# Queries and keys of a causal attention from one product per group, with copies across partitions

### What is the reference?

```python
qkv = jnp.einsum('bnd,ed->bne', layernorm(x), w_qkv)        # x (2, 2048, 128), w_qkv (192, 128)
q, k, v = jnp.split(qkv, 3, axis=-1)                         # 64 features each
sim = jnp.einsum('bid,bjd->bij', q, k) * 64 ** -0.5          # causal mask, softmax over j
x = x + jnp.einsum('bnd,od->bno', softmax(sim) @ v, w_out) + b_out
# then: top 2 of 8 experts for each token of layernorm(x)
h = gelu(x2n @ w1[e] + b1[e]); y = h @ w2[e] + b2[e]         # w1 (8, 128, 512), w2 (8, 512, 128)
x = x + sum(weight * y)
```

### What was edited?

One product per group has the query weights and the key weights side by side: its output has the queries on partitions 0 to 63 and the keys on 64 to 127. ScalarE writes four copies of 64 partitions each from it: rounded queries to the lower and to the upper half of `q_hi`, rounded keys to the upper half of `k_hl` and to the lower half of `k_h1`. VectorE writes the keys' remainder to the lower half of `k_hl` and the queries' remainder to `q_lo`. The stages QP and KP become one, QK, with one bank and one place in the order.

```diff
-    READERS = {"XT": "a", "QP": "av", "KP": "av", "VP": "a", "MX": "v", "MR": "a",
+    READERS = {"XT": "a", "QK": "av", "VP": "a", "MX": "v", "MR": "a",
-    ACT_LATE = {"XT": 0.2, "QP": 0.04, "KP": 0.21, "VP": 0.2, "MR": 0.04, "X2T": 0.2, "RT": 0.25}
-    DVE_LATE = {"QP": 0.2, "KP": 0.64, "MX": 0.35, ...
+    ACT_LATE = {"XT": 0.2, "QK": 0.1, "VP": 0.2, "MR": 0.04, "X2T": 0.2, "RT": 0.25}
+    DVE_LATE = {"QK": 0.7, "MX": 0.35, ...
-        gaps = [0, XT_GAP + PACE, PACE, PACE, PACE + MX_GAP] + [PACE] * (len(parts) - 1)
-        parts = [("XT", 0), ("QP", 0), ("KP", 0), ("VP", 0)] + parts
+        gaps = [0, XT_GAP + PACE, PACE, PACE + MX_GAP] + [PACE] * (len(parts) - 1)
+        parts = [("XT", 0), ("QK", 0), ("VP", 0)] + parts
...
-                    for i in range(2):
-                        sp.dma_start(wq_dup[i * DH:(i + 1) * DH, :], w_qkv[0:DH, :]).then_inc(wqkv_in, 16)
-                        sp.dma_start(wk_dup[i * DH:(i + 1) * DH, :], w_qkv[DH:2 * DH, :]).then_inc(wqkv_in, 16)
+                    sp.dma_start(wqk[:, :], w_qkv[0:2 * DH, :]).then_inc(wqkv_in, 16)
...
-            a.activation(wqT[:, :], st[0][:, 0:P], copy).then_inc(wT_copied, 1)
-            a.activation(wkT[:, :], st[0][:, P:2 * P], copy).then_inc(wT_copied, 1)
+            a.activation(wqkT[:, :], st[0][:, 0:P], copy).then_inc(wT_copied, 1)
...
-                elif stage == "QP":
+                elif stage == "QK":
 
                     if G >= QR:
                         act.wait_ge(scores_ready, FIRST_STEP[G - QR + 1])
-                    a.activation(q_hi[:, G % QR], ps[:, :], copy).then_inc(bank_act, 1)
-                elif stage == "KP":
-
+                    a.activation(q_hi[0:DH, G % QR], ps[0:DH, :], copy)
                     if G >= KR:
                         act.wait_ge(scores_ready, FIRST_STEP[GB])
-                    a.activation(k_hl[:, keys_of(G)], ps[:, :], copy).then_inc(k_hi_ready, 1)
-                    a.activation(k_h1[0:DH, keys_of(G)], ps[0:DH, :], copy).then_inc(bank_act, 1)
+                    a.activation(k_hl[DH:P, keys_of(G)], ps[DH:P, :], copy)
+                    a.activation(k_h1[0:DH, keys_of(G)], ps[DH:P, :], copy).then_inc(k_hi_ready, 1)
+                    a.activation(q_hi[DH:P, G % QR], ps[0:DH, :], copy).then_inc(bank_act, 1)
...
-                elif stage == "QP":
-
+                elif stage == "QK":
+
+                    dve.wait_ge(k_hi_ready, G + 1)
+                    if G >= KR:
+                        dve.wait_ge(scores_ready, FIRST_STEP[GB])
+                    v.tensor_tensor(k_hl[0:DH, keys_of(G)], ps[DH:P, :], k_hl[DH:P, keys_of(G)].bitcast(f32),
+                                    ALU.subtract)
                     dve.wait_ge(bank_act, ACT_READS[item(stage, G) - 1])
                     if G >= QR:
                         dve.wait_ge(scores_ready, FIRST_STEP[G - QR + 1])
                     v.tensor_tensor(q_lo[0:DH, G % QR], ps[0:DH, :], q_hi[0:DH, G % QR].bitcast(f32),
-                                    ALU.subtract).then_inc(bank_dve, 1)
-                elif stage == "KP":
-                    dve.wait_ge(k_hi_ready, G + 1)
-                    v.tensor_tensor(k_hl[DH:P, keys_of(G)], ps[DH:P, :], k_hl[DH:P, keys_of(G)].bitcast(f32),
                                     ALU.subtract).then_inc(bank_dve, 1)
...
-            pe.wait_ge(wqkv_in, 96)
+            pe.wait_ge(wqkv_in, 48)
-            t_.transpose(st[0][:, 0:P], wq_dup[:, :], ident[:, :])
-            t_.transpose(st[0][:, P:2 * P], wk_dup[:, :], ident[:, :])
+            t_.transpose(st[0][:, 0:P], wqk[:, :], ident[:, :])
...
-                elif stage in ("QP", "KP"):
-                    if stage == "QP":
-                        pe.wait_ge(wT_copied, N_WEIGHTS)
-                        pe.wait_ge(bank_act, ACT_READS[item("XT", G) - 1])
-                    t_.matmul(ps[:, :], (wqT if stage == "QP" else wkT)[:, :], xT[:, r], start=True,
-                              stop=True).then_inc(bank_full, 1)
+                elif stage == "QK":
+                    pe.wait_ge(wT_copied, N_WEIGHTS)
+                    pe.wait_ge(bank_act, ACT_READS[item("XT", G) - 1])
+                    t_.matmul(ps[:, :], wqkT[:, :], xT[:, r], start=True, stop=True).then_inc(bank_full, 1)
```

More of the change, by code:

```diff
@@ L50, in preln_attention_moe @@
     FAR = 1 << 20
-    N_FILLS, N_CONSTS, N_WEIGHTS = 20, 10, 5
+    N_FILLS, N_CONSTS, N_WEIGHTS = 20, 10, 4
     XR, HR, WR = 4, 4, 4
@@ L85, in preln_attention_moe @@
     EARLIEST = -1.2
-    ACT_LATE = {"XT": 0.2, "QP": 0.04, "KP": 0.21, "VP": 0.2, "MR": 0.04, "X2T": 0.2, "RT": 0.25}
-    DVE_LATE = {"QP": 0.2, "KP": 0.64, "MX": 0.35, "MR": 0.32, "OP": 0.32, "LG": 0.32, "RT": 0.27,
+    ACT_LATE = {"XT": 0.2, "QK": 0.1, "VP": 0.2, "MR": 0.04, "X2T": 0.2, "RT": 0.25}
+    DVE_LATE = {"QK": 0.7, "MX": 0.35, "MR": 0.32, "OP": 0.32, "LG": 0.32, "RT": 0.27,
                 "RK": 0.32, "LN1": 0.32, "NORM1": 0.32, "LN2": 0.1, "NORM2": 0.32, "C1": 0.32, "CN": 0.32, "B": 0.9}
@@ L172, in preln_attention_moe @@
         incl = sb("incl", [P, E, E])
-        wq_dup, wk_dup, wv_ = sb("wq_dup", [P, D]), sb("wk_dup", [P, D]), sb("wv_", [DH, D])
+        wqk, wv_ = sb("wqk", [P, D]), sb("wv_", [DH, D])
         wo_ = sb("wo_", [P, DH])
-        wqT, wkT, wvT = sb("wqT", [D, P]), sb("wkT", [D, P]), sb("wvT", [D, DH])
+        wqkT, wvT = sb("wqkT", [D, P]), sb("wvT", [D, DH])
         wo_aug = sb("wo_aug", [DH + 1, D + 1])
@@ L934, in _ @@
                     if n == (0, 0):
-                        pe.wait_ge(bank_act, ACT_READS[item("QP", G) - 1])
-                        pe.wait_ge(bank_dve, DVE_READS[item("KP", G) - 1])
+                        pe.wait_ge(bank_act, ACT_READS[item("QK", G) - 1])
+                        pe.wait_ge(bank_dve, DVE_READS[item("QK", G) - 1])
                     ins = t_.matmul(ps[:, 0:width], q_hi[:, G % QR, t * P:(t + 1) * P], k_hl[:, k0:k0 + width],
@@ L952, in _ @@
                         pe.wait_ge(bank_act, ACT_READS[item("MR", G) - 1])
-                        pe.wait_ge(bank_dve, DVE_READS[item("QP", G) - 1])
+                        pe.wait_ge(bank_dve, DVE_READS[item("QK", G) - 1])
                     wait_count(pe, probs_ready, s - BR + 1)
```

### Where does the old version spend its time?

The page is one execution under the profiler, slowest core; times in us unless marked ns, Lnnn a source line. Parts: engine busy times, 40 slices in busy tenths (PEclk is TensorE's granted clock), DMA queues, the critical chain, the costliest instruction groups (busy, mean ns, idle before and its releaser), DMA issues.

```text
span 381.2 us, 7823 instructions
## 1 busy us (share of the span) xinstructions
PE 318.6 (84%) x2110; PEld 245.5 (64%) x2110; DVE 237.0 (62%) x908; ACT 163.7 (43%) x443; POOL 162.6 (43%) x191
## 2 busy tenths in 40 slices
PE   2977889979888998999974896998989999999700
PEld 1544546555544655655533896997989999999700
DVE  6744767877744784874664474577646656666553
ACT  2234335335443344434422535344545556666400
POOL 5200111656607111727561683577545554555500
PEclk9989999999999999999998999899999999999965
DMA  4990000000001000101012122122342222222679
GB/s 114 316 315 2 0 0 3 29 31 28 29 2 49 7 2 2 43 14 42 31 35 63 50 67 69 49 67 80 94 111 63 71 67 71 62 78 73 177 199 292
DMA packets 39035, 27.62 MB, mean 72 GB/s; under 512 B 4703, under 2 KB 35778, under 8 KB 38994
## 3 DMA queue, kind: packets, MB, share of 16 engines
q1 hardware_dynamic: 30450, 16.56, 16.4%
q0 software_dynamic: 4320, 8.47, 6.6%
q10 hardware_dynamic: 4224, 2.10, 1.8%
HBM read 15.95 MB, written 11.61 MB: 72 GB/s over the span
## 4 chain that ended last, share of the span: by engine, by line
PE 65%; DVE 11%; issue 7%; DMA 5%; POOL 3%; ACT 3%; SPq 3%; DVEq 0%; POOLq 0%; ACTq 0%
PE pv L904 15%; PE st L891 14%; PE pv L868 10%; PE wk L922 5%; PE wk L937 4%; PE st L960 3%; PE st L961 3%; PE st L878 2%; POOL dispatched_rows L454 2%; DMA xn<-expert_results 2%; DMA expert_results<-y_ring,xg 2%; PE wk L987 1%; DVE stats L573 1%; PE wk L976 1%; PE wk L916 1%
## 5 line engine op out<-in xcount | busy, mean ns | idle before, releaser
L547 ACT ACTIVATE hT<-st,b1T 128x128 f32<-128x128 f32 x284 | 81.3, 367 | 65.5 <-PE st L891 65.2
L463 POOL DMA_INDIRECT expert_results<-y_ring,xg x71 | 70.1, 987 | 60.2 <-DVE y_ring L607 53.2
L454 POOL DMA_INDIRECT dispatched_rows<-rows,slot x64 | 63.4, 990 | 56.2 <-DVE slot L746 39.7
L891 PE MATMUL st<-xgT,w_st 128*128 128x128 f32 x568 | 76.7, 279 | 2.8 <-ACT hT L547 1.6
L904 PE MATMUL pv<-w_sb,hT 128*128 x568 | 76.8, 279 | 0.0
L891 PEld LDWEIGHTS st<-xgT,w_st 128*128 128x128 f32 x568 | 70.6, 195 | 3.3 <-DVE w_st L597 3.1
L868 PE MATMUL pv<-prob,V 128*65 128x512 f32 (+3 forms) x160 | 72.4, 534 | 0.0
L514 ACT ACTIVATE prob<-st 128x512 f32<-128x512 f32 (+1 forms) x80 | 42.6, 532 | 69.2 <-PE st L961 40.0
L904 PEld LDWEIGHTS pv<-w_sb,hT 128*128 128x128 f32 x568 | 69.7, 194 | 1.2 <-issue 0.3
L651 DVE TENSOR_REDUCE mpart<-wk 128x1 f32<-128x512 f32 (+2 forms) x80 | 46.1, 605 | 14.9 <-PE wk L940 8.4
L604 DVE TENSOR_TENSOR y_ring<-pv,b_all 128x128 f32<-128x128 f32 x71 | 20.6, 290 | 39.2 <-PE pv L904 39.0
(11 more groups left out here) (161 smaller groups left out, 361.6 us busy)
## 6 DMA issues: line engine op xcount, KB each, us to landing
xg<-dispatched_rows SPq DMA_DIRECT2D x71, 65.0 KB
w_sb<-in_L_ffn_w_dram SPq DMA_DIRECT2D x16, 256.0 KB, 6.0
xs_<-in_L_attn_x_dram SPq DMA_DIRECT2D x8, 256.0 KB, 4.6
out_dram<-xs_ ACTq DMA_DIRECT2D x8, 256.0 KB, 4.9
expert_results<-y_ring,xg POOLq DMA_INDIRECT x71
dispatched_rows<-rows,slot POOLq DMA_INDIRECT x64
xn<-expert_results SPq DMA_DIRECT2D x4, 256.0 KB, 4.9
rows<-expert_results SPq DMA_DIRECT2D x4, 256.0 KB, 5.2
```

Source lines behind the costliest of these rows:

```text
L454: g.indirect_dma_start(out=disp, out_offset=bass.IndirectOffsetOnAxis(ap=slot[:, r, k, n:n + 1], axis=0), in_=rows[:, r, n, k, :], in_offs ...
L463: g.indirect_dma_start(out=ys, out_offset=bass.IndirectOffsetOnAxis(ap=goes_to[:, n % UN], axis=0), in_=y[:, n % UN, :], in_offset=None, b ...
L547: ins = a.activation(hT[:, k % HR, c * P:(c + 1) * P], h_ps[half][:, i * P:(i + 1) * P], ACT.Gelu, bias=b1T[:, bass.ds(e * FC + c, 1)])
L891: ins = t_.matmul(h_ps[half][:, i * P:(i + 1) * P], w1_st[:, k % WR, c * P:(c + 1) * P], xgT[:, k % XR], start=True, stop=True)
```

### How long did it take before?

| what | value |
|---|---|
| median of 3 runs | 380.35 us (379.75 to 388.91) |
| the profiled execution's own time | 382.95 us |
| its span in the trace | 381.2 us |
| PE busy | 318.6 us, 84% |
| PEld busy | 245.5 us, 64% |
| DVE busy | 237.0 us, 62% |
| ACT busy | 163.7 us, 43% |
| POOL busy | 162.6 us, 43% |
| share of L922 (both products) in the chain that ended last | 5% |

### Did it help?

The kernel now needs 3.5% more time.

| what | before | after |
|---|---|---|
| median | 381.62 us (4 runs) | 395.55 us (4 runs, 393.49 to 397.36) |
| ratio | | 1.035, 95% interval 1.030 to 1.041 |
| profiled execution's own time, its span | 382.95, 381.2 us | 393.49, 391.7 us |
| PE busy | 318.6 us | 322.9 us |
| DVE busy | 237.0 us | 236.7 us |

The kernel is slower by 3.5%. The spans differ by 10.5 us, and the last exponential of the attention starts 10.75 us later: the whole difference lies in the attention stage, and the expert stage behind it takes what it took.

A forecast was written before the change was run, and what follows sets the result against it. TensorE was taken to bound the attention stage, whose pace sets the end. From 380.35 us, less 8.8 for products and 0.2 at the start, plus 4.5 for waiting and queue shifts, came 375.9 us, range 371 to 381 us.

The forecast's parts named there:

- What binds before the change: Attention stage, up to about 200 us: TensorE bounds the kernel, busy 45.67 and 42.85 of 50 us; the end follows.
- The products removed, up to 8.8 us: Attention stage: one 512-column product fewer per group, eight in all; 3.6 us in the first two groups, 5.2 us later.
- 0.5 us per group comes back as waiting, 4 us in all: Attention stage: later operands, a longer-held bank and late exponentials cost TensorE 0.5 us per group, given its slack and other work.
- The clock was priced at 1.00 throughout: Attention stage: TensorE's granted clock was read as 1.00 in the two 50 us windows before the change.
- The strongest way to the other side: Attention stage: copies stop exponentials and TensorE 2.1 us in eight groups, 17 us against 8.8; about 388 us; over 2% slower 0.07.

### Why was the prediction wrong?

**The main cause.** The change put a block of four copies on ScalarE and two remainders on VectorE, 3.3 us from the first copy to the last remainder, and in four of seven groups this block stands ahead of the previous group's row maxima in VectorE's order. In one of them the partial maxima were ready at 33.3 us, and the reduction that finishes them ran at 39.04 us. TensorE, which had the maxima next in its own order, sat idle for 3.54 and 3.53 us in two groups and for 2.14 us in a third, and each time the granted clock fell to the lower of its two levels, 1.2 GHz instead of 2.4: the windows over two of these places show a mean of 0.76 and 0.73 where the kernel before had 1.00. The kernel took 394.31 us, and with the one reduction of 0.14 us moved ahead of the remainders on VectorE alone it took 381.45 us on the same chip. By ratio to the kernel before, that is 1.035 against 0.997.

**What binds before the change: held.** In the kernel before TensorE was busy 86 and 91% of the two stretches from 50 to 150 us, the expert stage behind kept its length, and the end moved with the attention stage: 10.75 us at its last exponential, 10.5 us in the span.

**The products removed, up to 8.8 us: sized as a bound, and hardly collected.** The product is gone, but in the first group, where it saves 1.7 us, the copies and remainders behind it take that back in full: the first score product starts at 16.18 us against 15.98 us. With the maxima moved ahead on VectorE alone, the last exponential of one trace started 4.5 us earlier than that of the kernel before (193.28 against 197.74 us), and the times differ by 0.3%, with an interval that holds zero. The best that these runs show for this form is about half of the 8.8 us, and that in single traces only.

**The step that failed: "0.5 us per group comes back as waiting, 4 us in all".** The forecast looked for the wait among the group's own scores and the exponentials behind ScalarE's block. What waited was the previous group's maxima, a different piece of work that shares only VectorE's order with the block. The diff hinted at it: two stages with their own nominal delays on VectorE (0.2 and 0.64) became one with 0.7. The maxima (0.32 in the same list) stood between the two in five of the seven groups; of these they fell behind the whole block in three and ahead of it in two. The block was mis-sized as well: put at 2.8 us from the product's end to the first score product, it measured 3.5 us in the first group (12.72 to 16.18 us), since the copies start 0.60 to 0.62 us apart and not 0.5, and the two remainders of 0.69 us run one after the other. In place of 4 us the change gave back all of its saving and some 14 us more.

**The clock was priced at 1.00 throughout.** The forecast read it so in the rows before and kept it. With TensorE's gaps filled by repeated products, and the maxima just as late (39.13 against 39.33 us), the windows were at 1.00 again and the kernel took 1.001 of the kernel before (0.995 to 1.007) instead of 1.035. So most of the loss, 3.4% of the time, went with the low clock: the waits themselves were about paid for by the product that was removed. TensorE's busy time agrees: it rose from 318.6 to 322.9 us although up to 8.8 us of products were gone, so what was left took up to 13 us longer (an estimate from these figures), while its time without work, span less busy time, rose by only 6.2 us. The Trainium skill, page "TensorE: Matmul & The Clock Gate", section "Why this matters for your kernels", warns that idle gaps between bursts of matmuls drop the throughput in the middle of a kernel; by that rule the two longest waits should cost more than their length, and the traces agree: after the wait of 3.54 us the values' product took 1.91 us, after none or one of 1.77 us it took 1.05 us. The length of a wait alone does not settle it. The wait of 2.14 us was followed by a low clock too (mean 0.66 from 116 to 121 us), and so were waits of 1.07 and 1.56 us before score products (mean 0.51 from 65.9 to 69.4 and from 144.4 to 147.9 us). The kernel before stayed at 1.00 through a wait of 2.38 us, and with only the maxima of three groups moved the same wait, 2.37 us, came with a low clock from 76.7 to 83.5 us.

**The strongest way to the other side was the wrong one.** It had ScalarE's block stop the exponentials and with them TensorE for 2.1 us in all eight groups, to 388 us. With the maxima ahead of the product in every engine's order, the block was as long and stood in every group, with one place less per group in the banks' rotation as in the kernel after, and the kernel took 382.86 us against 385.4 us. The block by itself costs no more than the product saves. Nor does the order by itself: the kernel before, with the maxima behind the keys in three groups, took 387.09 us against 385.4 us, ratio 0.999, and TensorE waited 1.77 instead of 1.33 us. Of the combinations tried, only both together cost 3.5%.

**What stays open.** How the 3.4% divides among the three places, and the two stretches of low clock before score products, was not tried one by one, and the filling does extra products whose own small cost is not known. In the one trace with the gaps filled the attention stage still ended 3.6 us later than before, so the waits may not be paid for in full. Why the block is a chain and not spread can be read but was not varied: the keys' remainder starts only after the third copy. It then runs beside the fourth copy: in the kernel after the one reads partitions 64 to 127 of the bank from 37.73 us and the other 0 to 63 from 37.65 us. The Trainium skill, page "PSUM — Partial Sum Buffer", section "Terms", says that two engines must not use one bank in the same 32 partitions at once, reads included; no run here shows what would happen.

### What carries over to other kernels?

When two stages are merged in a kernel with fixed orders, list for every engine what stood between them, and ask what the piece that falls behind now waits for; work of another group that is merely next in the order can cost more than the merged work itself. Where a change makes TensorE wait longer in one piece than it did (here 3.5 instead of 1.3 us), price a stretch behind it at half clock too, as a risk and not a certainty, and test it by filling the gap: here that told the clock from the wait in one run. A saved product counts only if its copies end earlier too.

### What did the runs show that was not expected?

- A copy of 64 partitions by 512 took 0.59 us on ScalarE, one of 128 partitions 0.60 us, and it made no difference whether it wrote to the partitions it read from or 64 away. Halving the partitions saves nothing, so four half copies cost a third more than three copies.
- Filling idle TensorE time with useless products made the kernel faster, by 3.4% as ratios to the kernel before.
- The first exponential came at 24.48 us in the run of the kernel before with only its later order changed, and at 27.94 us in the kernel before, though the work ahead of it is the same. TensorE was at its higher level earlier: the second group's two products took 1.10 and 1.02 us there, and 2.05 and 1.67 us in the kernel before. The Trainium skill, page "TensorE: Matmul & The Clock Gate", section "What's actually happening", says that the number of slow matmuls at the start differs from run to run of one kernel; the two traces agree, with 3.5 us between them. Differences of a few microseconds between single traces therefore mean little, and the medians decide.
- With one product per group TensorE stayed slow for longer at the start. The small product with the mask takes 0.33 us at the lower level and 0.23 us at the higher. It first took 0.23 us at 25.80 and 16.12 us in the two traces with two products per group, and not before 35.79 us in any of the five with one. This may be a part of why so little of the saving is collected; no run was made to show it.
